# GINE layers: the one-hot of an item from four compares with a per-partition number, each with its sum

## The chip, the cores and the metric

The kernel runs on one core of a Trainium2 chip. The metric is the device time of one execution in microseconds (us); less is better. The engines are named as in the profile: PE (TensorE; PEld its weight loads), DVE (VectorE), ACT (ScalarE), POOL (GpSimd) and SP (SyncE). SBUF and PSUM are the two on-chip memories; PE writes to PSUM only. "DVEq" rows are work of DVE's sequencer: register arithmetic, loads of a register from SBUF, assertions.

## The reference, cut to what matters

A graph network over 3125 nodes of 128 features and 50000 edges that are sorted by destination. Four stages follow one another: an attention layer with two heads, an attention layer with one head, three GINE layers, and an edge MLP. The change is in the GINE layers alone:

```
for l in range(3):
    e = edge_attr @ W_lin[l] + b_lin[l]              # 50000 x 32 by 32 x 128
    msg = relu(x[src] + e)                           # a row of 128 for each edge
    agg = segment_sum(msg, dst, num_segments=3125)   # sum over the edges of a node
    h = x + agg
    h = relu(h @ W1[l] + b1[l]) @ W2[l] + b2[l]
    x = relu(batch_norm(h, gamma[l], beta[l]))
```

All arithmetic that the change touches is fp32.

## The kernel before

Nodes are cut into 25 blocks of 128. Edges are cut into 98 groups of 512, an edge group being four sub-tiles of 128 edges (`SUBS = 4`). An item is a pair of an edge group and a node block that its edges reach; there are 122 items (`ITEMS`), in the order of the edges, so about 1.24 items for each group.

In a GINE layer (`gine_layer`, run three times) each item goes through these steps:

- PE, `product`: the edge term of the group, eight small matmuls into PSUM (`E`, L1432).
- DVE, `message`: the one-hot of the item (L1555), then, after `between()`, the sum of `E` and the gathered source rows (L1567, into `vs`). The one-hot has, for each of the four sub-tiles, a 128 x 128 fp32 matrix with a one where the destination of an edge (partition) is the node (column); destinations outside the block give a row of zeros.
- ACT, `message`: the ReLU (L1648).
- PE, `summed`: four matmuls (eight passes in the trace) of the messages by the one-hot, which give the sums of the block's nodes (L1441).
- DVE, `accumulated`: the sums are added to the block's columns of `ACC` (L1576), two items later.

`hots` are four buffers for the one-hots (two in the tile `hot`, two in `lk`), used in turn; before L1555 writes one, DVE waits for `o_ready` of the item four before. `rel_all` holds each edge's destination less the block's first node, one fp32 number for each partition, item and sub-tile. `iota` is a constant row 0..127 in every partition (in `consts`). `small` is a tile of 128 x 8 x 2 numbers of which the attention stages use rows 0 to 2.

Source rows come in two ways. Most groups are gathered by POOL: four indirect DMAs of 128 rows (L1418) from `source_rows_narrow` into a ring of eight slots. POOL's loop waits with `gi_free` until the group eight before is used up. Ten groups (`MADE`: groups 15, 23, ..., 87) are not gathered but made on PE: DVE writes bf16 one-hots of sources against all 25 node blocks (L1548, `hots_of`, three or four for each item), and PE multiplies them with the layer's node table, split in three bf16 parts (L1450, `selected`); ACT copies the result, PE turns it (L1458), ACT copies again. This goes on beside items 0 to 79 of a layer, "the making half" below.

SP waits for each group's gather (L1380) and reports landings in order (`gi_landed`); DVE waits for that before L1567. DVE reads an item's group, slot and block numbers into registers ahead of L1567 (L1559) and L1576 (L1289).

At the end of a layer the sums go through two matmuls, a batch norm over all nodes and a transpose, and the new node table is written to `source_rows_narrow`, which the next layer's gathers wait for.

Of the kernel before, what the change touches and what calls it, by code (L numbers as in the profile page):

```python
# [23 lines left out]
ALU = mybir.AluOpType  # L24
# [3 lines left out]
P = 128  # L28
# [6 lines left out]
SUBS = 4  # L35
# [54 lines left out]
def build(nc, t):  # L90

    with ExitStack() as ctx:
        def sb(name, shape, dt=F32):
            return ctx.enter_context(nc.sbuf_tensor(name, shape, dt))

        def sem(name):
            return ctx.enter_context(nc.semaphore(name))
# [16 lines left out]
        iota = consts[:, C_IOTA:C_IOTA + P]  # L114
# [49 lines left out]
        rel_all = sb("rel_all", [P, ITEMS, SUBS])  # L164
# [21 lines left out]
        small = sb("small", [P, 8, 2])  # L186
# [839 lines left out]
        def second_attention(dram, target):  # L1026
# [253 lines left out]
        gi = {k: sem(f"gine_{k}") for k in (  # L1280
            "hot_done", "e_ready", "added", "msg", "o_ready", "acc_done", "cleared")}
# [20 lines left out]
        def gine_layer(layer):  # L1302
# [10 lines left out]
            hots = [hot[:, s, :, :] for s in range(2)] + [lk[:, s, :].rearrange("p (j n) -> p j n", j=SUBS) for s in range(2)]  # L1313
# [49 lines left out]
            with nc.Block() as block:  # L1363
# [139 lines left out]
                def _(v):  # L1503
# [47 lines left out]
                    def message(i, s, turn, s4, turn4, between):  # L1551
                        n = done + i
                        if not isinstance(i, int) or i >= 4:
                            v.wait_ge(gi["o_ready"], done + i - 3)
                        v.tensor_tensor(hots[s4], iota.unsqueeze(1).broadcast_to([P, SUBS, P]),  # L1555
                                        rel_all[:, bass.ds(i, 1), :].rearrange("p a j -> p (a j)").unsqueeze(2).broadcast_to([P, SUBS, P]),
                                        ALU.is_equal).then_inc(gi["hot_done"], 1)
                        between()
                        _, (g, slot) = nc.values_load_multi_w_load_instructions(  # L1559
                            groups_blocks[0:1, bass.ds(i, 1), 0:2], engines=(mybir.EngineType.DVE,),  # L1560
                            min_val=0, max_val=GROUPS - 1)
                        slot = nc.s_assert_within(slot, 0, RING + MADE - 1)
                        v.wait_ge(gi_landed, layer * GROUPS + g + 1)
                        if not isinstance(i, int) or i >= 2:
                            v.wait_ge(gi["msg"], done + i - 1)
                        v.wait_ge(gi["e_ready"], n + 1)
                        v.tensor_tensor(vs[:, s, :].rearrange("p (j d) -> p j d", j=SUBS), E,  # L1567
                                        ring[:, bass.ds(slot, 1), :, :].rearrange("p a j d -> p (a j) d"), ALU.add).then_inc(gi["added"], 1)
# [9 lines left out]
                    def step(at, q, making, finishing):  # L1578
                        blocks = PER_ITEM[q] if making is not None else []
                        if at(0):  # L1580
                            message(*at(0), lambda: hots_of(making, blocks[:2]))
                        if at(2):
                            accumulated(*at(2))
                        hots_of(making, blocks[2:])
# [16 lines left out]
                    for c in range(CHUNKS):  # L1601
                        v.wait_ge(gn_turned, base + c + 1)
                        rows = bank_of(4 + c % 4, c).rearrange("p (b d) -> p b d", d=D)
                        a, n = c * CB, BLOCKS_OF[c]
# [790 lines left out]
```

## Time and profile before

| | us |
|---|---|
| median of 3 runs | 4014.09 |
| lowest, highest | 4006.45, 4016.25 |
| the profiled execution, its own time | 4016.54 |
| its span, first to last instruction | 4014.7 |
| the GINE layers in it, first gather to last L1567 | 1524.9 to 2952.6 |

The profile is of one execution. Busy time of an instruction runs from its start to its end; on DVE an instruction's end can overlap the start of the next, so the distance between starts (called pitch below) is what an instruction takes up. "Idle before" an instruction is the time in which its engine ran nothing, with what ended it; "issue" is time for which the trace shows no wait. A row with "x2" stands for two instructions in succession.

### The profile page before, as it was taken

What the parts mean: (1) busy time and instruction counts of PE and PEld (TensorE: products, weight loads), DVE (VectorE), ACT (ScalarE), POOL (GpSimd) and SP (SyncE); (2) the same over time, 40 slices, a digit from 0 to 9 for tenths busy, and PEclk for the clock granted to TensorE, in tenths of its full rate; (3) what the DMA queues carried; (4) which work ended last, traced back from release to release, by engine and by line L of the source; (5) the groups of instructions that cost most, each with busy time, mean ns of one, the idle gap of its engine ahead of it and who ended that gap; (6) DMA issues with size and microseconds to landing.
All of it is one profiled execution on the core that took longest, in us unless ns stands there. A gap on an engine that the chain in (4) does not pass through costs nothing. (4 is left out here: it accounts for less than half of the span.)

```text
span 4014.7 us, 99580 instructions
## 1 busy us (share of the span) xinstructions
PE 3570.0 (89%) x22950; PEld 2605.0 (65%) x23163; DVE 2819.5 (70%) x6963; ACT 1643.7 (41%) x3239; POOL 2377.0 (59%) x2434
## 2 busy tenths in 40 slices
PE   6999999996999976997689975999767999999996
PEld 3677777774666653555445554555546888888893
DVE  5888888886777776665466644666447888888884
ACT  3666666664666662221222223122133333333334
POOL 4455555554777747777677775777734444444430
PEclk7999999996999997997799976999678999999997
DMA  4333333332333323222222222222223333333320
GB/s 125 83 98 99 100 100 99 99 100 56 88 88 88 87 49 95 69 67 71 70 67 68 69 70 66 68 69 69 70 75 100 109 107 107 107 110 110 109 79 16
DMA packets 286534, 338.84 MB, mean 84 GB/s; under 512 B 60096, under 2 KB 233315, under 8 KB 286019
## 3 DMA queue, kind: packets, MB, share of 16 engines
q0 software_dynamic: 91616, 214.95, 19.8%
q1 hardware_dynamic: 140625, 94.68, 8.8%
q10 hardware_dynamic: 54162, 27.77, 2.4%
q8 instruction: 44, 0.72, 0.1%
q14 instruction: 87, 0.71, 0.1%
HBM read 321.09 MB, written 16.07 MB: 84 GB/s over the span
## 5 line engine op out<-in xcount | busy, mean ns | idle before, releaser
L1418 POOL DMA_INDIRECT shared<-source_rows_narrow,gine_idx x1056 | 1055.3, 999 | 372.1 <-issue 320.9
L1757 POOL DMA_INDIRECT shared<-source_rows,idx_all x416 | 428.9, 1031 | 502.1 <-DVE vs L1878 353.7
L802 POOL DMA_INDIRECT shared<-source_rows,idx_all x488 | 463.7, 950 | 377.3 <-PE psum L852 262.4
L1567 DVE TENSOR_TENSOR vs<-psum,shared 128x512 f32<-128x512 f32 x366 | 253.2, 692 | 471.0 <-SPq L1380 227.4
L1094 POOL DMA_INDIRECT shared<-source_rows_narrow,gine_idx x392 | 373.1, 952 | 151.8 <-issue 105.1
L1782 PE MATMUL psum<-weight_all,pm 128*128 128x256 f32 x1664 | 377.2, 380 | 0.0
L1432 PE MATMUL psum<-gine_lin,ea 32*128 32x128 f32 x2928 | 206.3, 355 | 159.2 <-DVE vs L1567 109.0
L1782 PEld LDWEIGHTS psum<-weight_all,pm 128*128 128x128 f32 x1664 | 308.7, 191 | 39.1
L1432 PEld LDWEIGHTS psum<-gine_lin,ea 32*128 32x128 f32 x2928 | 130.2, 207 | 313.5 <-issue 202.2
L1648 ACT ACTIVATE sm<-vs 128x512 f32<-128x512 f32 x180 | 113.3, 630 | 520.2 <-DVE vs L1567 505.7
L1648 ACT ACTIVATE pm<-vs 128x512 f32<-128x512 f32 x186 | 117.1, 630 | 477.9 <-DVE vs L1567 458.3
L1441 PE MATMUL psum<-hot,pm 128*128 128x128 f32 x1488 | 245.2, 315 | 12.3 <-ACT pm L1648 10.8
L1450 PE MATMUL psum<-hot_t,shared 128*128 128x512 bf16 x840 | 219.7, 384 | 35.3 <-DVE hot_t L1548 32.2
L852 PEld LDWEIGHTS psum<-shared,pt 128*128 128x128 f32 x1952 | 237.0, 192 | 18.0 <-DVE zsum L983 0.5
L1909 DVE TENSOR_TENSOR ACC<-ACC,psum 128x256 f32 x416 | 175.1, 421 | 100.0 <-PE psum L1800 51.9
L1836 ACT ACTIVATE neg<-sm 64x512 bf16<-64x512 f32 x104 | 65.3, 628 | 438.2 <-DVE sm L1884 438.2
L1441 PE MATMUL psum<-lk,sm 128*128 128x128 f32 x1440 | 238.9, 316 | 3.1 <-DVE ACC L1576 1.5
L852 PE MATMUL psum<-shared,pt 128*128 128x128 f32 x1952 | 237.7, 275 | 0.1
L835 PE MATMUL psum<-lk,att_b 128*128 128x512 f32 x488 | 235.7, 601 | 1.8 <-DVE lk L950 1.8
L1771 PE MATMUL psum<-shared,hot_t 128*128 x1248 | 211.1, 276 | 25.7 <-DVE neg L1890 17.8
L1441 PEld LDWEIGHTS psum<-hot,pm 128*128 128x128 f32 x1488 | 209.3, 217 | 35.7 <-ACT pm L1648 20.5
L1450 PE MATMUL psum<-neg,shared 128*128 128x512 bf16 x840 | 218.2, 382 | 12.4 <-DVE neg L1548 9.3
(296 smaller groups left out, 7845.1 us busy)
## 6 DMA issues: line engine op xcount, KB each, us to landing
rel<-rel_rows SPq DMA_DIRECT2D x244, 128.0 KB
ea<-in_edge_attr_tiles SPq DMA_DIRECT2D x416, 64.0 KB
ea<-in_edge_attr ACTq DMA_DIRECT2D x366, 64.0 KB
shared<-source_rows_narrow,gine_idx POOLq DMA_INDIRECT x1448
shared<-source_rows,idx_all POOLq DMA_INDIRECT x904
rel<-quad_rel_rows SPq DMA_DIRECT2D x104, 128.0 KB
source_rows<-ACC SPq DMA_DIRECT2D x12, 512.0 KB, 2.9
source_rows_narrow<-TMP SPq DMA_DIRECT2D x24, 256.0 KB, 2.4
```

Source lines behind the costliest of these rows:

```text
L802: pool.indirect_dma_start(out=gath[:, i % 4, j, 0:width], out_offset=None, in_=dram, in_offset=bass.IndirectOffsetOnAxis(ap=idx_all[:, i, ...
L835: e.matmul(S[h], att_b[:, att[h], :], lk[:, h, :], start=True, stop=True).then_inc(s_ready, 1)
L852: last = e.matmul(O[h], pt[:, h, j, :], rows[:, s4, j, h * D:(h + 1) * D], start=(j == 0), stop=(j == SUBS - 1))
L1094: pool.indirect_dma_start(out=ring[:, g % RING, j, :], out_offset=None, in_=dram, in_offset=bass.IndirectOffsetOnAxis(ap=gine_idx[:, g, j: ...
L1418: pool.indirect_dma_start(out=ring[:, g % RING, j, :], out_offset=None, in_=table1, in_offset=bass.IndirectOffsetOnAxis(ap=gine_idx[:, g, ...
L1432: last = e.matmul(E[:, j, :], ea[rows, s, :], gine_lin[rows, layer, :], start=True, stop=True)
L1441: last = e.matmul(O[s4], pms[s4][:, j * P:(j + 1) * P], hots[s4][:, j, :], start=(j == 0), stop=(j == SUBS - 1))
L1450: last = e.matmul(made_sum, X_parts[:, b, k, :], one_hot[b % HOT_SLOTS], start=(b == 0 and k == 0), stop=(b == NODE_BLOCKS - 1 and k == SP ...
L1567: v.tensor_tensor(vs[:, s, :].rearrange("p (j d) -> p j d", j=SUBS), E, ring[:, bass.ds(slot, 1), :, :].rearrange("p a j d -> p (a j) d"), ...
L1648: a.activation(pms[s4], vs[:, s, :], ACT.Relu).then_inc(gi["msg"], 1)
L1757: pool.indirect_dma_start(out=gath[:, q % 4, j, :], out_offset=None, in_=table, in_offset=bass.IndirectOffsetOnAxis(ap=quad_idx[:, q, j:j ...
L1782: last = e.matmul(H2[:, j, :], h1[:, h, j * P:(j + 1) * P], w2[h], start=(h == 0), stop=(h == 1))
```

## The change

```
                         if not isinstance(i, int) or i >= 4:
                             v.wait_ge(gi["o_ready"], done + i - 3)
-                        v.tensor_tensor(hots[s4], iota.unsqueeze(1).broadcast_to([P, SUBS, P]),
-                                        rel_all[:, bass.ds(i, 1), :].rearrange("p a j -> p (a j)").unsqueeze(2).broadcast_to([P, SUBS, P]),
-                                        ALU.is_equal).then_inc(gi["hot_done"], 1)
+                        for j in range(SUBS):
+                            last = v.tensor_scalar(hots[s4][:, j, :], iota, rel_all[:, bass.ds(i, 1), j:j + 1].rearrange("p a j -> p (a j)"),
+                                                   None, ALU.is_equal, ALU.add, accum_out=small[:, 3 + j, s:s + 1])
+                        last.then_inc(gi["hot_done"], 1)
                         between()
```

One DVE instruction that compared two SBUF operands, `iota` and `rel_all`, each repeated, over 128 x 512 elements, becomes four DVE instructions. Each compares the 128 columns of `iota` with one number for each partition, the sub-tile's column of `rel_all`, and writes the same 128 x 128 part of the one-hot. Each also adds up its results for each partition and writes this sum to a column of `small` (rows 3 to 6), which nothing reads. The semaphore `hot_done` is raised by the fourth. Nothing else changes: the same waits, matmuls and transfers.

## Rows read from the trace of the kernel before

**Rows 1.** The page's first part: the span.

```profile
span 4014.7 us, 99580 instructions
```

**Rows 2.** Groups by line on POOL: count | busy us, mean ns | idle before, releasers.

```profile
L1418 POOL DMA_INDIRECT shared<-source_rows_narrow,gine_idx x1056 | 1055.3, 999 | 372.1 <-issue 320.9 <-POOLq L1363 48.7 <-POOLq L302 2.5
```

**Rows 3.** L1418 by itself, all three layers: ns min/median/max, first and last start.

```profile
L1418 POOL DMA_INDIRECT shared<-source_rows_narrow,gine_idx x1056: 940/944/3247, 1524.9 to 2949.0; - x176
```

**Rows 4.** Waits in 1500 to 2990 us: us in total, times, longest.

```profile
DVE vs L1567 <- SPq L1380: 227.4, 95, 4.8
```

**Rows 5.** Timeline of layer 2: its first gather, first L1567, last gather, last L1567.

```profile
2009.30 2.05 POOL L1418 DMA_INDIRECT shared<-source_rows_narrow,gine_idx  x1 [23.65 <-POOLq L1363]
...
2020.18 0.69 DVE L1567 TENSOR_TENSOR vs<-psum,shared 128x512 f32<-128x512 f32 x1 [0.33 <-issue]
...
2466.26 0.95 POOL L1418 DMA_INDIRECT shared<-source_rows_narrow,gine_idx  x1 [0.30 <-issue]
2469.94 0.69 DVE L1567 TENSOR_TENSOR vs<-psum,shared 128x512 f32<-128x512 f32 x1 [4.81 <-SPq L1380]
```

**Rows 6.** Timeline of DVE in layer 1, after the making half.

```profile
1870.09 0.68 DVE L1555 TENSOR_TENSOR lk<-consts,rel_all 128x512 f32<-128x512 f32 x1
1871.75 0.69 DVE L1567 TENSOR_TENSOR vs<-psum,shared 128x512 f32<-128x512 f32 x1 [0.97 <-issue]
...
1874.54 0.69 DVE L1567 TENSOR_TENSOR vs<-psum,shared 128x512 f32<-128x512 f32 x1 [0.98 <-issue]
```

**Rows 7.** Timeline of POOL over the same stretch.

```profile
1870.21 1.38 POOL L1418 DMA_INDIRECT shared<-source_rows_narrow,gine_idx  x1 [0.30 <-issue]
1871.89 0.94 POOL L1418 DMA_INDIRECT shared<-source_rows_narrow,gine_idx  x1 [0.30 <-issue]
```

**Rows 8.** Timeline: first and last of 132 gathers that start inside L1555.

```profile
1556.67 1.22 POOL L1418 DMA_INDIRECT shared<-source_rows_narrow,gine_idx  x1 [0.30 <-issue]
...
2944.76 1.43 POOL L1418 DMA_INDIRECT shared<-source_rows_narrow,gine_idx  x1 [0.30 <-issue]
```

**Rows 9.** Timeline of the second attention stage: gathers (L1094) beside other DVE work.

```profile
1053.28 0.35 DVE L1256 SCALAR_TENSOR_TENSOR ACC<-ACC,factors,psum 128x128 f32 x1 [0.17 <-PE psum L1131]
1053.39 0.94 POOL L1094 DMA_INDIRECT shared<-source_rows_narrow,gine_idx  x1 [0.30 <-issue]
...
1153.71 0.35 DVE L1222 TENSOR_SCALAR neg<-rel,consts 128x512 bf16<-128x512 bf16 x1
1153.78 1.09 POOL L1094 DMA_INDIRECT shared<-source_rows_narrow,gine_idx  x1 [0.30 <-issue]
```

**Rows 10.** DVE in the first attention stage: pointer scalars; an accumulator's read.

```profile
703.25 0.34 DVE L982 SCALAR_TENSOR_TENSOR ACC<-ACC,factors,psum 128x128 f32 x1
703.50 0.21 DVE L983 SCALAR_TENSOR_TENSOR zsum<-zsum,factors 128x1 f32 x1
...
704.63 0.08 DVE L959 DVE_READ_ACCUMULATOR2_ANT small<- 128x1 f32 x1
704.63 0.69 DVE L959 CUSTOM_DVE_ANT_0 sm<-psum,neg 128x512 f32<-128x512 f32 x1
```

**Rows 11.** Timeline of DVE at the end: four small instructions in succession.

```profile
3965.44 0.38 DVE L2197 BATCH_NORM_AGGREGATE row_mv<-row_stats 128x2 f32<-128x6 f32 x4
```

**Rows 12.** Timeline of DVE in layer 1, making half: one item, L1567 to L1567.

```profile
1753.84 0.69 DVE L1567 TENSOR_TENSOR vs<-psum,shared 128x512 f32<-128x512 f32 x1 [1.37 <-SPq L1380]
1754.78 0.29 DVE L1576 TENSOR_TENSOR ACC<-ACC,psum 128x128 f32 x1 [0.25 <-PE psum L1441]
...
1755.25 0.68 DVE L1555 TENSOR_TENSOR lk<-consts,rel_all 128x512 f32<-128x512 f32 x1
1755.85 0.35 DVE L1548 TENSOR_SCALAR hot_t<-shared,consts 128x512 bf16 x1
...
1757.10 0.69 DVE L1567 TENSOR_TENSOR vs<-psum,shared 128x512 f32<-128x512 f32 x1 [0.64 <-PE psum L1432]
```

**Rows 13.** L1555 by itself, its register work on DVE's sequencer: ns min/median/max.

```profile
L1555 DVEq FUSED_REGOPS  x252: 57/75/89, 1573.4 to 2851.6; - x126
```

## The prediction

> **What bounds the kernel now.** I read the page first for the span [rows 1] and for which lines fall into the GINE layers, 1525 to 2953 us. Then I took the groups by line of POOL, because the change touches only these layers and something has to set their pace. The 1056 gathers of L1418 take 1055.3 us, and ahead of them lie 320.9 us of "issue", 0.30 us before each, and two waits of 48.7 us together, which are the starts of layers 2 and 3, when POOL waits for the new table [rows 2]. So inside a layer POOL never waits for anything: it issues gather after gather, 352 for each layer. The reader should see that `gi_free`, the wait that would hold POOL back when the items are late, never shows.
>
> The waits say the same from the other side: DVE's L1567 waited 95 times, 227.4 us, for SP's L1380, that is, for a gather to land [rows 4]. And a layer ends with the gathers: in layer 2 the first starts at 2009.30, the last at 2466.26 and lands just before the last L1567 at 2469.94 [rows 5]. A layer is 460.6 us from first gather to last L1567, and 352 gathers with 0.30 us between them are nearly all of it. POOL's stream sets the pace; PE and DVE follow.
>
> Next I looked at one gather by itself. Its median is 944 ns, its mean 999 [rows 2, 3]: a few are long. The timelines of DVE and POOL side by side show which. L1555 starts at 1870.09, a gather starts at 1870.21 and takes 1.38 us. The next starts at 1871.89, inside L1567 (from 1871.75), and takes 0.94 [rows 6, 7]. Of all 1056 gathers, 132 start between 0.05 and 0.56 us after the start of an L1555, and every one of these is long: they end as if they had started about 0.56 us after it. Their mean is 1.276 us, the first and the last of them stand in [rows 8]. Gathers that start inside L1567, which reads PSUM and one SBUF tensor, are never long. So a gather's start is held while the compare of two SBUF operands runs.
>
> **What the change removes.** The held time: 132 x (1.276 - 0.943) = 44.0 us, 14.1 to 15.5 us in each layer. As POOL sets the pace, this comes off the end, if nothing else becomes later.
>
> **What it adds: does a new compare hold a gather too?** The trace has no fp32 compare with a sum. The nearest rows are two. L1256 reads one SBUF tensor, one from PSUM and a number for each partition from SBUF; a gather 0.11 us into it takes 0.94 [rows 9]: held time 0. L1222, a bf16 compare of one SBUF tensor with a number, holds a little: a gather 0.07 us into it takes 1.09, so it is free about 0.22 us after the compare's start [rows 9]. If each of the four held 0.22 of its 0.26 us, a gather would start inside the four (1.04 us, 366 times over 1056 gathers 1.27 us apart) in 366/1056 x 1.04/1.27 = 0.28 of the cases and wait 0.09 us in the mean: 0.28 x 0.09 x 1056 = 27 us held in place of 44, a gain of 17. I take the first end, no hold: L1222 is done with 512 columns in 0.35 us where L1555 needs 0.68 [rows 6, 9], so it runs in a faster way that an fp32 operation with a sum need not share, and L1256 is nearer in type, width and operands.
>
> The Trainium skill, "SBUF — State Buffer", section "Who interferes with whom", states that `tensor_scalar` in the form that also writes out its accumulator does not enter the modes that take the port pair shared with GpSimd. By that rule the hold would be 0 and the gain 44 us; by L1222's row the gain would be 17. No run before the change shows that form.
>
> **What it adds: DVE's time.** L1555 takes 0.60 us of pitch (1755.25 to 1755.85) [rows 12]. A 128 x 128 fp32 operation with a number from SBUF takes 0.25 (L982 to L983), and an accumulator's read of 0.08 us costs no pitch behind a long operation: the next L959 starts with it [rows 10]. The engine alone then needs 4 x 0.26 - 0.60 = 0.44 us more for an item. But DVE's sequencer issues in order, and what comes next is the register load for L1567, which already begins with the compare's start and delays L1567 to 1.66 us after it [rows 6]. Seven more instructions (three compares, four reads) at the pitch of the smallest ones in succession, (0.38 - 0.16)/3 = 0.074 us [rows 11], are 0.52 us; up to three more address computations of 0.057 us [rows 13] make it 0.69. Were the reads not hidden at all, it would be 4 x (0.26 + 0.08) - 0.60 + 0.17 = 0.93. Call this x; I take 0.55, near the sequencer's count without most of the address work, as 0.074 is a pitch that includes engine time. Bounds: 0.44 and 0.93.
>
> Is that hidden? What hides it is the time in which DVE waits for PE and for gathers. Its shortest round in the making half is 0.94 (L1567 to L1576) + 0.47 (to L1555) + 1.66 = 3.07 us [rows 6, 12]; after it, 2.79 (1871.75 to 1874.54) [rows 6]. A layer bound by DVE alone would take 10.9 us to the first L1567 [rows 5], 79 rounds of 3.07 and 42 of 2.79: 371 us + 121x. The layer bound by POOL will take 460.6 - 14.7 = 446 us. So the whole gain stands while x is below (446 - 371)/121 = 0.62, and is gone at (460.6 - 371)/121 = 0.74. With x = 0.55 DVE needs 3.62 us for an item in the making half, slower than the gathers (446/122 = 3.66 as a mean, but about 3.5 there, since of eight groups seven are gathered: 7/8 x 4 x 1.245 / 1.24); it falls behind by some 10 us, which the ring of eight slots absorbs, and catches up after item 79, where it needs 3.34 and the gathers of a whole group bring 1.24 items in 5.0 us.
>
> The Trainium skill, "VectorE: DVE Perf Modes", section "Rules for kernel authors", says to minimize the count of DVE operations; four for one, with reads, goes against it. By that rule the layer would be slower wherever DVE sets the pace, which the trace does not show for L1555's stretch; it is the second rival below.
>
> PE, ACT, SP and the waits are untouched; the last item's one-hot is made before its gather lands, so the tail of a layer is hidden under that wait [rows 5].
>
> **The sum.** 44.0 us off POOL's stream, 4 us given back for items that are still late at the ends of the three layers (about 1.3 us each): -40. The profiled execution's own time is 4016.5 (span 4014.7, 1.8 around it), which gives 3976.5; it lies 2.4 above the median of the runs, 4014.1, so the predicted median is 3974.
>
> **Rivals.** (1) The new compares hold the gathers as well, like L1222: gain 17 or less, 3997 and up; the compares would be changed and the hold stay. For it speaks that L1222 and L1548 have the same form of operands, against it L1256. (2) The other side, slower: DVE becomes the bound. It needs x above 0.74, that is, 0.34 us pitch for each compare with its read and addresses. Each 0.1 us beyond costs 121 x 0.1 x 3 = 36 us; at x = 0.93, 371 + 113 = 484 us for a layer, 23 more than now, 4084 in all. For it speaks that DVE's round has only 0.4 to 0.6 us to spare in the making half; against it, that the smallest pitches of the trace stay below. (3) x between the two, 0.62 to 0.74: a part of the gain, 3976 to 4014.
>
> **How the numbers follow.** No hold and x up to 0.64 or so: 0.60, giving 3962 to 3984; its own range. A part of the gain by (1) or (3), 3984 to 4002: 0.15. Within 0.3% of now, 12 us, about what a measurement of this kernel can tell from no change, from the same two: 0.12. Slower by (2): 0.13, of which half goes beyond 4034. The range 3960 to 4034 leaves out that half, 0.07, and some 0.05 below. Faster 0.75, same 0.12, slower 0.13.
>
> **What would show it.** In the new profile: L1418's mean falls from 999 to about 955 ns, and no gather that starts inside the new compares is longer than 1.1 us. POOL's idle time stays "issue" but for the layers' starts; if it shows waits for `gi_free`, DVE is late by over a ring. Compares show as 128 x 128 rows of 0.28 to 0.35 us at 0.26 pitch with reads beside them. L1567's waits for SP's L1380 become fewer. The prediction is wrong if rounds in the making half exceed 3.8 us, or if gathers in a compare stay long.

## The result and the profile after

| | median | range | ratio to before |
|---|---|---|---|
| before (4 runs beside it) | 4012.45 us | 4006.45 to 4016.25 | |
| after (4 runs) | 4067.53 us | 4064.08 to 4069.55 | 1.0138 [1.0121, 1.0154] |

The change makes the kernel 55 us slower, where 40 us less was predicted. From line 1556 on, a line of the new kernel is one higher than in the old: the message add is L1568, the compares are L1556.

The page's span is 47.4 us longer than in [rows 1]:

```profile
span 4062.1 us, 102898 instructions
```

POOL's group of gathers, with the columns of [rows 2]:

```profile
L1418 POOL DMA_INDIRECT shared<-source_rows_narrow,gine_idx x1056 | 1006.9, 954 | 470.8 <-issue 311.3 <-SPq L1376 102.7 <-POOLq L1363 54.4
```

The gathers by themselves, with the columns of [rows 3]:

```profile
L1418 POOL DMA_INDIRECT shared<-source_rows_narrow,gine_idx x1056: 938/944/3228, 1526.8 to 3001.1; - x176
```

The gathers did get shorter: 48.4 us less busy, a mean of 954 ns in place of 999. But POOL now waits 102.7 us for SP's L1376, which counts up `gi_free`. In [rows 2] this wait is absent. DVE has become late by more than the ring holds. The compares (count, ns min/median/max, first and last start):

```profile
L1556 DVEq FUSED_REGOPS  x1008: 57/57/96, 1575.4 to 2931.4; - x168
L1556 DVE TENSOR_SCALAR_CACHE_REDUCE hot<-consts,rel_all x744: 326/341/348, 1547.5 to 3007.8; 128x128 f32<-128x128 f32 x186
L1556 DVE DVE_READ_ACCUMULATOR hot<-consts,rel_all x744: 74/82/86, 1547.7 to 3008.1; 128x1 f32 x186
```

and the waits between 1500 and 3050 us (us in total, times, longest):

```profile
DVE vs L1568 <- issue: 212.4, 270, 1.6
...
PEld psum L1450 <- DVE neg L1548: 94.9, 98, 2.6
...
DVE vs L1568 <- SPq L1380: 25.8, 26, 2.9
```

The message add no longer waits for gathers, 25.8 us in place of the 227.4 of [rows 4]. It waits for "issue", time for which the trace shows no other engine and in which DVE's sequencer does the register work ahead of the add, and PE waits for DVE's one-hots.

The three layers do the same work, so I compare them first. These are the timeline's first gather, last gather and last message add of layers 1 and 2:

```profile
1526.75 2.12 POOL L1418 DMA_INDIRECT shared<-source_rows_narrow,gine_idx  x1 [2.44 <-POOLq L302]
...
2022.81 0.95 POOL L1418 DMA_INDIRECT shared<-source_rows_narrow,gine_idx  x1 [0.30 <-issue]
2030.22 0.69 DVE L1568 TENSOR_TENSOR vs<-psum,shared 128x512 f32<-128x512 f32 x1 [0.60 <-issue]
2049.65 2.05 POOL L1418 DMA_INDIRECT shared<-source_rows_narrow,gine_idx  x1 [25.90 <-POOLq L1363]
...
2494.61 0.95 POOL L1418 DMA_INDIRECT shared<-source_rows_narrow,gine_idx  x1 [0.30 <-issue]
2503.40 0.69 DVE L1568 TENSOR_TENSOR vs<-psum,shared 128x512 f32<-128x512 f32 x1 [0.69 <-PE psum L1432]
```

Layer 1 is 503.5 us long, layer 2 is 453.8, and layer 3, read the same way, 484.7. Before they were 463.7, 460.6 and 460.3. So layer 2 became 6.8 us faster, and the others 39.8 and 24.4 slower. A price paid by every item can't do that. The difference lies at one place. Here is DVE in layer 1, where its loop over eight items turns (last two operations of one pass, first ones of the next):

```profile
1643.86 0.34 DVE L1548 TENSOR_SCALAR neg<-shared,consts 128x512 bf16 x1
1644.12 0.45 DVE L1548 TENSOR_SCALAR shared<-shared,consts 128x512 bf16 x1
1647.03 0.34 DVE L1556 TENSOR_SCALAR_CACHE_REDUCE hot<-consts,rel_all 128x128 f32<-128x128 f32 x1 [2.45 <-issue]
...
1647.30 0.34 DVE L1556 TENSOR_SCALAR_CACHE_REDUCE hot<-consts,rel_all 128x128 f32<-128x128 f32 x1
...
1649.31 0.35 DVE L1548 TENSOR_SCALAR hot_t<-shared,consts 128x512 bf16 x1 [0.87 <-issue]
1651.06 0.69 DVE L1568 TENSOR_TENSOR vs<-psum,shared 128x512 f32<-128x512 f32 x1 [1.39 <-issue]
```

and the same place in layer 2:

```profile
2185.31 0.40 DVE L1548 TENSOR_SCALAR neg<-shared,consts 128x512 bf16 x1
2185.64 0.34 DVE L1548 TENSOR_SCALAR shared<-shared,consts 128x512 bf16 x1
2185.99 0.35 DVE L1556 TENSOR_SCALAR_CACHE_REDUCE hot<-consts,rel_all 128x128 f32<-128x128 f32 x1
```

In layer 1 DVE stands 2.45 us and waits for nothing that the profile shows, then 0.87 and 1.39 us more; in layer 2 it goes straight on. Once the loop runs steadily, a pass of eight items takes 36 to 38 us in layer 1, 35.0 in layer 3, and 31.2 in layer 2.

A queue shows what it waits for. q14 carries instructions: 87 packets and 0.71 MB before, 176 and 1.44 MB after. The programs of DVE, ACT, POOL and SP, as built, have 5162 + 2088 + 2955 + 882 = 11087 instructions before, or 127 to a packet, so the old kernel fetched each about once. Its layers 1 to 3, from first gather to last message add (packets, MB, share):

```profile
q14 instruction: 16, 0.13, 0.1%
...
q14 instruction: 17, 0.14, 0.1%
...
q14 instruction: 15, 0.12, 0.1%
```

and those of the new kernel:

```profile
q14 instruction: 59, 0.48, 0.3%
...
q14 instruction: 20, 0.16, 0.1%
...
q14 instruction: 58, 0.48, 0.3%
```

Three packets more are the longer program. The other 40 in layers 1 and 3 are refetches, five for each of the loop's eight turns. In the stand of 2.45 us above, from 1644.2 to 1647.0 us, the queue moves one of them:

```profile
q14 instruction: 1, 0.01, 1.1%
```

The next two start at 1647.41 and 1649.94 us, beside the two shorter stands. At the same place of layer 2, from 2185.3 to 2188.0 us, the queue moves none.

### The profile page after: what moved, and what is told of

Read it like the earlier page. It is cut to its first block and busy times, and to the rows that moved or that the text cites. A ratio compares the mean times of both kernels' runs of the same rounds, so it can differ in the third digit from the quotient of the medians.

```text
span 4062.1 us, 102898 instructions
## 1 busy us (share of the span) xinstructions
PE 3594.9 (88%) x22950; PEld 2584.0 (64%) x23163; DVE 3000.0 (74%) x9525; ACT 1646.5 (41%) x3239; POOL 2328.4 (57%) x2434
## 3 DMA queue, kind: packets, MB, share of 16 engines
q14 instruction: 176, 1.44, 0.1%
## 5 line engine op out<-in xcount | busy, mean ns | idle before, releaser
L1418 POOL DMA_INDIRECT shared<-source_rows_narrow,gine_idx x1056 | 1006.9, 954 | 470.8 <-issue 311.3
L1568 DVE TENSOR_TENSOR vs<-psum,shared 128x512 f32<-128x512 f32 x366 | 253.1, 692 | 296.0 <-issue 212.4
L1094 POOL DMA_INDIRECT shared<-source_rows_narrow,gine_idx x392 | 372.8, 951 | 152.2 <-issue 103.6
L1432 PE MATMUL psum<-gine_lin,ea 32*128 32x128 f32 x2928 | 204.9, 353 | 108.8 <-DMA ea<-in_edge_attr 60.6
L1432 PEld LDWEIGHTS psum<-gine_lin,ea 32*128 32x128 f32 x2928 | 129.3, 205 | 262.6 <-issue 114.4
L1450 PE MATMUL psum<-neg,shared 128*128 128x512 bf16 x840 | 232.4, 391 | 50.6 <-DVE neg L1548 43.6
L1556 DVE TENSOR_SCALAR_CACHE_REDUCE hot<-consts,rel_all 128x128 f32<-128x128 f32 x744 | 212.6, 341 | 48.5 <-PE psum L1441 26.9
```

The lines of the kernel that those rows point to most:

```text
L1094: pool.indirect_dma_start(out=ring[:, g % RING, j, :], out_offset=None, in_=dram, in_offset=bass.IndirectOffsetOnAxis(ap=gine_idx[:, g, j: ...
L1418: pool.indirect_dma_start(out=ring[:, g % RING, j, :], out_offset=None, in_=table1, in_offset=bass.IndirectOffsetOnAxis(ap=gine_idx[:, g, ...
L1432: last = e.matmul(E[:, j, :], ea[rows, s, :], gine_lin[rows, layer, :], start=True, stop=True)
L1450: last = e.matmul(made_sum, X_parts[:, b, k, :], one_hot[b % HOT_SLOTS], start=(b == 0 and k == 0), stop=(b == NODE_BLOCKS - 1 and k == SP ...
```

## The experiments

**Theory 1.** The change makes DVE's loop over eight items longer: 230 instructions before, 310 after (three more compares, four reads and three address computations for an item). The longer body doesn't stay in DVE's instruction buffer wherever it lies badly against the blocks in which the buffer is filled; there each turn fetches it anew. **Theory 2.** The loss is only the longer issue of each item. **Theory 3.** The accumulator reads, or a port that they share, hold DVE up.

The ratio of each goes by runs of the kernel before that were taken beside it (medians 4012.45 for the changed kernel, 4012.65 for e1 to e4, 4013.05 for e5 and e6). Layers are given from first gather to last message add, then q14's packets in them.

| kernel | layers 1, 2, 3 in us | packets | median, ratio to before [95%] |
|---|---|---|---|
| before | 463.7, 460.6, 460.3 | 16, 17, 15 | 4012.45 |
| after | 503.5, 453.8, 484.7 | 59, 20, 58 | 4067.53, 1.0138 [1.0121, 1.0154] |
| e1_pad_once | 462.4, 483.7, 454.5 | 19, 60, 18 | 4030.61, 1.0047 [1.0031, 1.0062] |
| e2_pad_each | 464.0, 457.1, 455.0 | 19, 21, 19 | 4002.69, 0.9973 [0.9963, 0.9984] |
| e3_code | 530.4, 491.5, 521.8 | 59, 20, 58 | 4175.08, 1.0406 [1.0390, 1.0422] |
| e4_no_sums | 449.1, 447.3, 447.3 | 17, 19, 17 | 3974.39, 0.9902 [0.9887, 0.9917] |
| e5_place | 483.5, 491.3, 448.0 | 57, 58, 16 | 4053.11, 1.0102 [1.0087, 1.0117] |
| e6_pad_hidden | 459.3, 453.5, 452.7 | 19, 20, 18 | 3992.93, 0.9952 [0.9939, 0.9966] |

**e1_pad_once: the same work, 64 places further on.**

```diff
                     v.wait_ge(part_low, twice + (layer + 1) * CHUNKS)
+                    for _ in range(64 if layer == 0 else 0):
+                        v.nop().then_inc(padded, 1)
```

> The changed kernel with 64 instructions that do nothing (a count on a semaphore nobody waits for) on VectorE ahead of the first GINE layer's items: the same work, each later instruction 64 places further on. Theory 1 (the longer loop body no longer stays in VectorE's instruction buffer, depending on where it lies): in the changed kernel the instruction queue q14 moved 59, 20 and 58 packets in layers 1, 2 and 3. By the places of the three loops in the program (310 instructions of body, packets of 8 KB or some 127 instructions), the shift by half a packet takes layers 1 and 3 out and layer 2 in: q14 about 20, 59 and 20 packets, layer 2 as long as layers 1 and 3 were (485 to 504 us from first gather to last message add), layers 1 and 3 about 454 us, and a time of 4010 to 4035 us. Theory 2 (only the issue time of more instructions per item): layers and packets as in the changed kernel, 4068 to 4073 us. Theory 3 (the accumulator reads, or a port they share): the same as theory 2.

Each added instruction only counts up a semaphore that nothing waits for. The median is 4030.61 us: 64 instructions that do nothing make the changed kernel 37 us faster. The instruction queue in layers 1 to 3:

```profile
q14 instruction: 19, 0.16, 0.1%
...
q14 instruction: 60, 0.49, 0.3%
...
q14 instruction: 18, 0.15, 0.1%
```

Layers 1 and 3 stop fetching anew and layer 2 starts to. Theories 2 and 3 foresaw no change.

**e2_pad_each: 64 ahead of each layer.** The edit is e1's with `range(64)`.

> The changed kernel with 64 such instructions ahead of each of the three GINE layers. Theory 1: by the places no loop then needs more packets than stay in the buffer: q14 about 20 packets in each layer, every layer about 454 us like layer 2 of the changed kernel, no idle of 2 us at the loop's turn, and 4067 - 50 - 31 = 3987 us plus up to 4 us a layer for the added instructions where they are not hidden: 3985 to 4002 us, so faster than the kernel before. Theories 2 and 3: 4068 to 4080 us.

4002.69 us, with 19, 21 and 19 packets: faster than before, with all of the new compares in it, and 0.7 us beyond the 3985 to 4002 that were expected. The added instructions are not free: the first message add of layer 2 came 17.3 us after its first gather (28.6 in layer 1, 17.6 in layer 3), where the changed kernel shows 10.9 (22.3 and 10.9). That is 6.3 us for 64, or 0.1 us each.

**e3_code: the old compare, with the length of the new code.**

```diff
                                         ALU.is_equal).then_inc(gi["hot_done"], 1)
+                        for _ in range(7 if isinstance(i, int) else 10):
+                            v.nop().then_inc(padded, 1)
```

> The kernel before, its single compare of two tensors kept, with as many do-nothing instructions behind it as the change adds: 10 in a looped item, 7 in one written out; the three loops then start at the same places of the program as in the changed kernel (1471, 2930, 4391) and have bodies of 310 and 311 instructions, without any of the new compares. Theory 1: q14 about 59, 20 and 58 packets in layers 1, 2 and 3, idle of some 2.5 us at the loop's turn in layers 1 and 3 alone, these two layers 20 to 45 us longer than layer 2, gathers still held (mean of L1418 near 999 ns), 4050 to 4090 us. Theory 2: all three layers equally long, packets as before plus 3, and at most 4030 us. Theory 3: like the kernel before, 4012 to 4030 us.

The queue in layers 1 to 3, and DVE at a turn of layer 1's loop:

```profile
q14 instruction: 59, 0.48, 0.3%
...
q14 instruction: 20, 0.16, 0.1%
...
q14 instruction: 58, 0.48, 0.3%
```

```profile
1647.37 0.34 DVE L1549 TENSOR_SCALAR shared<-shared,consts 128x512 bf16 x1
1650.26 0.69 DVE L1556 TENSOR_TENSOR hot<-consts,rel_all 128x512 f32<-128x512 f32 x1 [2.55 <-issue]
```

Without one new compare or accumulator read, the packets are those of the changed kernel to the last one, the 2.5 us at the turn are there, and layers 1 and 3 are 38.9 and 30.3 us longer than layer 2. So the loss of layers 1 and 3 needs neither; Theory 3 is out as its cause. The size was missed: 4175 us against 4050 to 4090. An estimate accounts for it: there are 1106 do-nothing instructions in a layer, and at the 0.1 us of e2, in place of the 0.074 of the prediction, three layers are 86 us longer if none is hidden. No run tests this by itself. A pass of layer 2's loop, without refetch, takes 34.0 us here.

**e4_no_sums: the compares without their sums.** Only the sums, which nothing uses, are left out; a loop body is then 278 instructions.

```diff
-                                                   None, ALU.is_equal, ALU.add, accum_out=small[:, 3 + j, s:s + 1])
+                                                   None, ALU.is_equal)
```

> The four compares without their sums, so no accumulator read follows one: 4 instructions fewer per item, a loop body of 278 instead of 310. It leaves out only the sums, which nothing uses. Theory 1: the shorter body stays in the buffer at all three places: q14 about 19 packets a layer, layers of 440 to 454 us; 3960 to 3990 us if these compares do not hold the gathers, up to 4005 us if they hold them as the compares of one tensor at L1548 did (76 gathers, 6.8 us in all). Theory 2: the issue time falls from 7 added instructions to 3, the excess of the changed kernel over what its gathers allow falls in the same share: about 4010 us, with packets unchanged in layers 1 and 3. Theory 3: 3970 us, also with packets unchanged.

3974.39 us, 1.0% faster than before and the fastest of all. The loops are shorter here and also start at other places. POOL's group, and then what POOL waited for in layer 1:

```profile
L1419 POOL DMA_INDIRECT shared<-source_rows_narrow,gine_idx x1056 | 1014.5, 961 | 371.3 <-issue 321.0 <-POOLq L1364 47.9 <-POOLq L302 2.4
```

```profile
POOL shared L1419 <- issue: 107.0, 351, 0.3
POOL shared L1419 <- POOLq L302: 2.4, 1, 2.4
```

POOL sets the pace again, as in [rows 2]. The gathers are held a little by these compares, 78 of them for 4.8 us in all, such as this one, which starts inside four compares:

```profile
1703.57 0.87 DVE L1557 TENSOR_SCALAR lk<-consts,rel_all 128x128 f32<-128x128 f32 x4
1703.83 1.03 POOL L1419 DMA_INDIRECT shared<-source_rows_narrow,gine_idx  x1 [0.30 <-issue]
```

**e5_place: the short body at other places.** e4 with e1's edit and `range((37, 30, 1)[layer])`.

> The four compares without sums, which took 3974 us, with 37, 30 and 1 do-nothing instructions ahead of layers 1, 2 and 3, so that their loop bodies (278 instructions) start at 1476, 2765 and 4027 of VectorE's program instead of 1439, 2698 and 3959. Theory 1 (the place decides): by the places at which the longer body fetched and did not, a body of 278 should fetch anew only where it starts in about the last sixth of a block of 128 instructions, and the shifts put the three starts across that sixth: at least one of the layers shows q14 near 57 to 60 packets and is 20 to 35 us longer than it was, and layers with fewer than 25 packets keep 447 to 455 us; 4000 to 4075 us in all, by the number of layers that fetch. Against it (a body without sums never fetches anew, or the sums and not the place were the cause): 17 to 20 packets in every layer and 3974 to 3982 us.

```profile
q14 instruction: 57, 0.47, 0.3%
...
q14 instruction: 58, 0.48, 0.3%
...
q14 instruction: 16, 0.13, 0.1%
```

4053.11 us. So e4 does not owe its time to a body that always fits: at two of three other places the same body fetches anew. Layer 1 grew by 34 us as expected, layer 2 by 44, which is more than the 35 I had set. These are the loops of layers 1, 2 and 3 in all eight kernels, by the place of their first instruction in DVE's program and by their length, counted in the programs as built with the accumulator reads of the trace; a star marks a loop that fetched anew:

| kernel | first place | length |
|---|---|---|
| before | 1415, 2488, 3563 | 230, 231, 231 |
| after, e3_code | 1471*, 2930, 4391* | 310, 311, 311 |
| e1_pad_once | 1535, 2994*, 4455 | 310, 311, 311 |
| e2_pad_each | 1535, 3058, 4583 | 310, 311, 311 |
| e4_no_sums | 1439, 2698, 3959 | 278, 279, 279 |
| e5_place | 1476*, 2765*, 4027 | 278, 279, 279 |
| e6_pad_hidden (below) | 1534, 3053, 4576 | 310, 311, 311 |

If the buffer is filled in blocks of 128 instructions, and the program's first one lies 39 to 46 places into a block, then each of the 24 loops that spans four blocks refetched, and each that spans three or fewer did not. With blocks of 64 or 256 no such start and number of blocks fits all 24. The blocks are worked out from these places and from the packets; no run shows them by themselves.

**e6_pad_hidden: the changed kernel without refetch, the padding under waits.** 64 in layer 1 where DVE waits 5.8 us for the source rows; 60 and 62 at the end of the layer before.

```diff
                         places_of_slots()
+                        padding(64)
...
+                    if more:
+                        padding(20)
                     for c in range(CHUNKS):
                         v.wait_ge(gn_turned, base + c + 1)
...
+                    if more:
+                        padding(40 + 2 * layer)
```

> The changed kernel with 64, 60 and 62 do-nothing instructions, put where VectorE waits anyway: behind the seven small operations ahead of the wait for the source rows in layer 1 (it waits 5.8 us there), and at the end of the layer before in layers 2 and 3 (20 ahead of the turned rows, where it waits 2.1 us, the rest ahead of the next layer's first copy, where it waits 3.5 us). At 0.1 us for each, as the layers' first message adds came 6.3 us later for 64, most of them is hidden. Theory 1: q14 near 20 packets in every layer, each about 455 us, and 4067.5 - 48 - 31 = 3988 us, with what isn't hidden of the added instructions 3986 to 3998 us; what is then left against the compares without sums (3974 us) is the price of the longer issue by itself. Theory 2 (issue time alone): 4068 us.

3992.93 us, 0.5% faster than before, 98 packets in all. POOL's group, with the columns of [rows 2]:

```profile
L1419 POOL DMA_INDIRECT shared<-source_rows_narrow,gine_idx x1056 | 1009.3, 956 | 392.6 <-issue 316.9 <-POOLq L1364 56.9 <-SPq L1377 16.2
```

Against the changed kernel these are 74.6 us, and the layers say the same: 44.2 and 32.0 us less in layers 1 and 3, 0.3 in layer 2. What remains against e4, 18.5 us, is what the sums cost where nothing is fetched anew, less the 4.8 us of held gathers that e4 has and this kernel has not. So Theory 2 is right for this smaller part.

## Why the prediction was wrong

- **POOL sets the pace**: right for the kernel before, and again in e4. In the changed kernel it holds no longer; the waits for `gi_free`, named as the sign of a DVE late by a ring, are there with 102.7 us, 57.4 in layer 1, 4.7 in layer 2 and 40.6 in layer 3.
- **The hold is removed, with none in its place**: right. 305 gathers start inside the new compares, and the longest of them takes 0.95 us; the mean is 954 ns where 955 was predicted. Rival 1 is out. The trace agrees with the rule of the Trainium skill, "SBUF — State Buffer", section "Who interferes with whom", that the form with an accumulator stays out of the modes that take the shared ports; the plain form, in e4, kept 78 gathers waiting.
- **The 40 us**: e4, which has the four compares and neither sums nor refetch, gained 38.3. The gain was there to be had. That the size is so near is in part chance: e4 holds gathers for 4.8 us, where the prediction gave back 4 for late items, and e4 escapes the refetch by the places of its loops.
- **The engine time of a compare**: right, 0.341 us at a pitch of 0.27 (1647.03 to 1647.30 in the loop turn of layer 1 above), where 0.26 was predicted.
- **DVE's issue, x = 0.55 for every item, hidden by the ring**: mis-sized. Without refetch a looped item takes 31.2/8 = 3.90 us, 0.83 above the 3.07 of the prediction and beyond the 0.74 at which the gain should be gone; it is also above the 3.8 that the prediction named as a sign of being wrong. An item written out behind the loops takes 2.8 in most cases, where 2.79 + 0.55 was predicted. The two partly make up for each other: DVE falls behind in the loop and catches up after it, but its last add comes 8.8 us after the last gather in layer 2 and not 3.7. That cost 18.5 us in all against e4 (e6). Before the change the adds also waited 207.3 us for PE (L1432), a row that the prediction does not use. No run separates how much of the 0.83 is the sequencer and how much PE, for which the adds of e4 wait 184 us.
- **What failed**: the step "DVE's time" priced the added instructions by their pitch alone and took that price to be the same for each item and layer. It left out that they stand in a loop and make its body longer: instruction fetch has no term in the sum, so it was put at nothing. The refetch at the loop's turn costs 74.6 us (after against e6). The three steps from before to e4, e6 and the changed kernel, -38.3 + 18.5 + 74.6 = 54.8 us, add up by construction and are a division of the loss, not a test of it. In the prediction's sum the term that failed is the 4 us "given back for items that are still late", with the ring to absorb the rest. The three layers together became 57.4 us longer although the gathers took 48.4 less, so 105.8 us were given back. In e6, without refetch, it is 26.9 us, and even there POOL waits 16.2 us for `gi_free`.
- **Rival 2**, DVE as the bound by a larger x, has the sign and about the time, and its condition, x above 0.74, is met in the loop by the 0.83 above. But it is not what made the kernel slower: by it all layers would be slower alike, and layer 2 became faster. **Rival 3**, a part of the gain, 3976 to 4014, is what was left without refetch: 3993 (e6).

The Trainium skill, "Runtime: NRT & Kernel Launch", section "Instruction fetch mechanics", states that a taken branch whose target is outside the two pages that the buffer holds waits for a fetch. The 2.45 us at the loop's turn agree with that. The blocks of 256 instructions that the section gives do not: the packets are 8 KB, come singly, and the places of the 24 loops fit only blocks of 128, so here the measurement decides.

## What to carry over

Before adding instructions to a loop, count its body on that engine, reads of accumulators and address computations included, and look at the instruction queue's packets in that stretch before and after: packets that grow with the turns of the loop are a stall that no row of the engine names, and the profile calls it "issue". If equal stages become unequal, look at where the code lies before pricing the operations. Take a sum only where it is used: leaving it out took 93 us off the changed kernel, as it shortened the loop, the issue and the compare together. But 74.6 of these are the refetch, which the shorter loop escaped by its place, and the place must be checked again after every edit ahead of the loop, as e5 shows.

## What the runs showed of the hardware

- A loop of 278 or 310 instructions on DVE runs without refetch or loses 4 to 8 us in each pass, by its place alone: a pass takes 31.2 us in layer 2 of the changed kernel and 35.0 in layer 3, and 29.7 in layer 2 of e4 and up to 37.7 in that of e5.
- An instruction of DVE that only counts up a semaphore takes about 0.1 us.
- The fp32 compare with a number takes 0.34 us at 0.27 pitch with its sum; without it four take 0.87 us together. With the sum it holds none of 305 gathers, without it 78, by 0.06 us in the mean.
